# Layer 2 attention: half of the squares on GpSimd, the first eviction of the turned numerators on ScalarE; layer 0 attention: scores one unit ahead

### What is the reference?

```python
# layer 0: k_rec and v_rec come from a latent of 32 columns
scores = clip(nan_to_num(q @ k_rec.T * scale), -1e4, 1e4) * decay      # decay depends on |i - j|
attn = softmax(clip(nan_to_num(scores), -1e4, 1e4))
x = x + (attn @ v_rec) @ Wo
...
# layer 2: a window of its own for each query and head
c = tanh(mixed_q @ wfq + bfq + (mean(mixed_q) @ wfg + bfg))
P = sigmoid(sum(c * up)) * S
Z = sigmoid(sum(c * uz)) * S
G = -(j - P) ** 2 * 2.0 / Z ** 2                                       # [query, key]
probs = softmax(q @ k.T / sqrt(8) + G)
x = x + (probs @ v) @ wo + bo
```

### What does the change do?

`Attention` takes a number `lead`. Layer 0 gives 1: TensorE then issues the scores of unit `u + 1` in step `u`, ahead of the turning of unit `u - 3`; at the last step of a sequence it issues those of the next sequence's first unit, and waits for that sequence's operands there. Layer 2 gives none; there GpSimd makes the square of the second head of a pair in two operations of 128 x 256 (`iota * width + offset`, then times itself), each unit one step ahead, ScalarE makes that of the first head alone and does `take_turned`, and VectorE only `left_over`, which `A.vector` then puts ahead of the unit's additions and takes for unit `u - 4`.

```diff
-    def __init__(self, nc, m, name, weights_ready, raw, v_taken=2, pad=0):
+    def __init__(self, nc, m, name, weights_ready, raw, v_taken=2, pad=0, lead=0):
...
                 if each_unit is not None and step < UNITS:
-                    each_unit(b, step)
+                    each_unit(b, j, step)
...
+        def rows_ready(b):
+            for loaded in self.rows_loaded:
+                pe.wait_ge(loaded, 2 * 16 * (b + 1))
...
-            for loaded in self.rows_loaded:
-                pe.wait_ge(loaded, 2 * 16 * (b + 1))
+            if first:
+                rows_ready(b)
+                for u in range(self.lead):
+                    scores(b, j, u)
+            elif not self.lead:
+                rows_ready(b)
             for step in self.steps(last):
-                if step < UNITS:
-                    scores(b, j, step)
+                if step + self.lead < UNITS:
+                    scores(b, j, step + self.lead)
+                elif step < UNITS and not last:
+                    if step + self.lead == UNITS:
+                        rows_ready(b + 1)
+                    scores(b + 1, 1 - j, step + self.lead - UNITS)
...
-    A = Attention(nc, m, "a0", weights_ready, 3, v_taken=3)
+    A = Attention(nc, m, "a0", weights_ready, 3, v_taken=3, lead=1)
...
         @block.gpsimd
         def _(pool):
-            A.gpsimd(pool)
+            def squares(b, j, u):
+                qt, hp = divmod(u, PAIRS)
+                h = head_of(hp, 1)
+                pool.wait_ge(A.s_ready, UNITS * b + u - 1 + UNITS)
+                pool.sem_inc(A.pool_fence, 1)
+                pool.tensor_scalar(from_centre[:, u % 2, :], w["iota"][:, :], width[:, j, qt, h:h + 1], offset[:, j, qt, h:h + 1],
+                                   ALU.mult, ALU.add).then_inc(centred, 1)
+                pool.wait_ge(centred, UNITS * b + u + 1)
+                pool.sem_inc(A.pool_fence, 1)
+                pool.tensor_tensor(square[:, u % S_RING, 1, :], from_centre[:, u % 2, :], from_centre[:, u % 2, :],
+                                   ALU.mult).then_inc(pool_square_ready, 1)
...
+            A.gpsimd(pool, each_unit=each_unit)
...
                 act.wait_ge(window_ready, b + 1)
-                for e in range(2):
-                    h = head_of(hp, e)
-                    ins = act.activation(square[:, u % S_RING, e, :], w["iota"][:, :], ACT.Square,
-                                         scale=width[:, j, qt, h:h + 1], bias=offset[:, j, qt, h:h + 1])
-                ins.then_inc(square_ready, 1)
-
-            A.scalar(act, take_projections, -1.0, before, takes_turned=False)
+                h = head_of(hp, 0)
+                act.activation(square[:, u % S_RING, 0, :], w["iota"][:, :], ACT.Square,
+                               scale=width[:, j, qt, h:h + 1], bias=offset[:, j, qt, h:h + 1]).then_inc(square_ready, 1)
+
+            A.scalar(act, take_projections, -1.0, before)
...
                 dve.wait_ge(square_ready, U + 1)
+                dve.wait_ge(pool_square_ready, U + 1)
...
-            A.vector(dve, weigh, window, takes_turned=True)
+            A.vector(dve, weigh, window)
```

More of the change, by code:

```diff
@@ L243 @@
     RAW_AT, SPLIT_AT, ROWS_AT, LOAD_AT, PREPARE_AT = 1, 3, 7, 9, 9
-    def __init__(self, nc, m, name, weights_ready, raw, v_taken=2, pad=0):
+    def __init__(self, nc, m, name, weights_ready, raw, v_taken=2, pad=0, lead=0):
         self.nc, self.m, self.name, self.pad = nc, m, name, pad
         self.weights_ready = weights_ready
-        self.raw, self.v_taken = raw, v_taken
+        self.raw, self.v_taken, self.lead = raw, v_taken, lead
         self.proj_steps = raw
@@ L730, in _, with negate_top @@
             pool.sem_inc(A.s_ready, UNITS)
-            def negate_top(b, u):
+            def negate_top(b, j, u):
                 U, slot = UNITS * b + u, u % S_RING
@@ L829, in layer2_attention @@
     square = m.carve(S_RING, 2, SEQ)
-    const_ready, window_ready, square_ready, wchain = (A.sem(n) for n in ("const_ready", "window_ready", "square_ready", "wchain"))
+    from_centre = m.carve(2, SEQ)
+    const_ready, window_ready, square_ready, wchain, centred, pool_square_ready = (
+        A.sem(n) for n in ("const_ready", "window_ready", "square_ready", "wchain", "centred", "pool_square_ready"))
     scale = -1.0 / float(np.sqrt(np.float32(HD)))
@@ L835, in _, with each_unit @@
         def _(pool):
-            A.gpsimd(pool)
+            def squares(b, j, u):
[9 more added lines that the diff above has]
+                                   ALU.mult).then_inc(pool_square_ready, 1)
+            def each_unit(b, j, u):
+                if u == 0:
+                    pool.wait_ge(window_ready, b + 1)
+                    pool.sem_inc(A.pool_fence, 1)
+                for v in ([0, 1] if u == 0 else [u + 1] if u + 1 < UNITS else []):
+                    squares(b, j, v)
+            A.gpsimd(pool, each_unit=each_unit)
         @block.sync
```

### What did one profiled run look like?

How to read it: one execution, slowest core, us unless ns; L and a number is a source line. 1 busy time by engine, 2 the same in 40 slices (tenths; PEclk the granted TensorE clock), 3 DMA queues, 4 the chain that set the end, 5 groups by cost and what they waited for, 6 DMA issues and landing times. The chain is left out here.

```text
span 3565.3 us, 70512 instructions
## 1 busy us (share of the span) xinstructions
PE 2737.2 (77%) x17730; PEld 1978.2 (55%) x17730; DVE 2380.0 (67%) x8156; ACT 1817.9 (51%) x4276; POOL 1096.7 (31%) x1397
## 2 busy tenths in 40 slices
PE   4888888643766739999999578849688888889585
PEld 2555555432355626666666467734465566557585
DVE  5888888845454448888888722343588888888523
ACT  3666666503321138777777334423577777763121
POOL 2222222102115431111110271631555445520535
PEclk9965555555678955555555599969555555559698
DMA  3112211095006722111111177826455555546365
GB/s 84 37 35 44 44 35 35 18 421 247 0 31 179 196 60 46 36 36 36 36 36 36 64 212 196 226 75 273 109 137 134 134 132 135 127 113 101 119 185 154
DMA packets 499678, 388.29 MB, mean 109 GB/s; under 512 B 168150, under 2 KB 452412, under 8 KB 497492
## 3 DMA queue, kind: packets, MB, share of 16 engines
q1 hardware_dynamic: 485076, 356.11, 36.4%
q0 software_dynamic: 14336, 29.39, 2.8%
HBM read 183.70 MB, written 201.65 MB: 108 GB/s over the span
## 5 line engine op out<-in xcount | busy, mean ns | idle before, releaser
L552 ACT ACTIVATE scratch<-scratch 128x256 f32<-128x256 f32 x1536 | 695.9, 500 | 511.4 <-POOL scratch L736 223.5
L424 PE MATMUL bank<-ident,scratch 128*128 128x128 f32 x3072 | 829.3, 423 | 101.3 <-DVE scratch L620 84.7
L424 PEld LDWEIGHTS bank<-ident,scratch 128*128 128x128 f32 x3072 | 536.8, 212 | 414.3 <-ACT scratch L552 207.2
L620 DVE SCALAR_TENSOR_TENSOR scratch<-bank,scratch 128x512 f16<-128x512 f32 x768 | 524.2, 683 | 36.9 <-ACT scratch L560 23.9
L413 PE MATMUL bank<-keep 48*128 48x256 bf16 x1536 | 452.0, 396 | 65.8 <-issue 52.4
L443 PEld LDWEIGHTS bank<-scratch 128*128 128x128 f16 x6144 | 332.3, 113 | 111.9 <-DVE scratch L626 57.4
L560 ACT ACTIVATE scratch<-bank 128x512 f16<-128x512 f32 x512 | 297.9, 582 | 83.1 <-PE bank L424 68.4
L443 PE MATMUL bank<-scratch 128*128 128x27 bf16 (+1 forms) x6144 | 309.2, 186 | 40.2 <-DVE scratch L626 36.4
L2131 POOL DMA_INDIRECT scratch<-answers,scratch x224 | 211.9, 946 | 264.6 <-DMA answers<-scratch 176.0
L336 POOL CAST scratch<-scratch 128x512 bf16<-128x512 f32 x192 | 102.4, 534 | 579.6 <-ACT scratch L885 486.6
L909 ACT ACTIVATE scratch<-w_iota,scratch 128x256 f32<-128x256 f32 x512 | 275.2, 589 | 1.6 <-DVE scratch L937 1.6
(11 more groups left out here) (270 smaller groups left out, 4273.2 us busy)
## 6 DMA issues: line engine op xcount, KB each, us to landing
numerators<-scratch SPq DMA_DIRECT2D x256, 168.0 KB, 3.0
keep<-operand_rows SPq DMA_DIRECT2D x192, 192.0 KB, 4.3
arena<-in_experts SPq DMA_DIRECT2D x142, 256.0 KB
arena<-in_experts SPq DMA_DIRECT2D x107, 322.0 KB
relative_keys<-scratch SPq DMA_DIRECT2D x32, 832.0 KB, 3.5
dispatched<-arena SPq DMA_DIRECT2D x5, 5120.0 KB, 39.0
answers<-arena SPq DMA_DIRECT2D x5, 5120.0 KB, 100.1
operand_rows<-scratch SPq DMA_DIRECT2D x96, 192.0 KB, 2.1
```

The source lines that it names most:

```text
L424: ins = pe.transpose(self.b_tr[u % 2][:, (e * QT + kt) * P:(e * QT + kt + 1) * P], self.p[:, u % P_RING, e, self.pad + kt * P:self.pad + ( ...
L552: ins = act.activation(self.p[:, u % P_RING, e, self.numbers], self.s[:, u % S_RING, e, :], ACT.Exp, bias=self.ext[:, u % S_RING, e:e + 1] ...
L620: dve.scalar_tensor_tensor(self.pT[:, slot, 1, :], self.b_tr[u % 2][:, :], NUMERATOR_SCALE, self.pT[:, slot, 0, :], ALU.mult, ALU.subtract ...
```

### How fast was the old version?

| | us |
|---|---|
| time, median of 3 runs | 3547.79 (3541.09 to 3552.64) |
| the profiled execution: its time | 3567.13 |
| its span | 3565.3 |
| PE busy | 2737.2 (77%) |
| VectorE (DVE) busy | 2380.0 (67%) |
| ScalarE (ACT) busy | 1817.9 (51%) |
| GpSimd (POOL) busy | 1096.7 (31%) |

### What did the forecast say?

The prediction took TensorE, the fullest engine, as layer 2's bound, with its 53 us of idle time all that could be won. Layer 2's 30 us and layer 0's 15 gave 3548 - 30 - 15 = 3503 us, range 3465 to 3540.

### Did it help?

Run time went down by 2.5%.

The kernel after takes 3460.66 us in the median of 4 runs (3447.04 to 3467.27), the kernel before 3550.22 us in the same comparison. The ratio is 0.9749, with a 95% interval of 0.9725 to 0.9772, so the change saves 2.5%, about 89 us.

The account below looks back on a forecast made before the run.

Parts of the forecast that it names:

- TensorE's 53 us of idle time in layer 2 are what can be won, and 30 come back: Layer 2's attention: TensorE, busy 596.97 of 650 us, sets the pace nearly alone; 30 of its 53 idle us return.
- VectorE loses an eviction of 0.685 us in each unit, 175 us of work, and ScalarE stays level: Layer 2: 0.685 x 256 = 175 us leave VectorE; ScalarE swaps a 0.589 us square for a 0.581 us eviction.
- the turned numerators wait for VectorE: Layer 2: turned numerators wait in PSUM for VectorE; TensorE waits for VectorE's sums and additions, 17.1 us before value products.
- GpSimd takes at most 1.4 us a unit, and its squares are not waited for: Layer 2: GpSimd's two added operations cost at most 355 us on top of 92, inside 650; squares start early enough.
- The slower outcome that was named, GpSimd setting the pace: Layer 2: GpSimd over 2.7 us a unit or slowing VectorE's reads, about 3585 us; slower by over 0.3% had chance 0.09.
- Layer 0 gives only 15 us, as both engines are nearly full and the turning now stands behind the scores: Layer 0's attention: earlier scores hide projections behind the clip's 49.1 us wait, but TensorE and VectorE are nearly full; 15 us.

### Why was the prediction wrong?

The direction was right, the size was not: 45 us were forecast and 89 us came.

**Main cause of the outcome.** Layer 2's attention went at the pace of TensorE and VectorE waiting for each other, and the change made VectorE light: its busy time in a unit fell from 2.14 of 2.60 us to 1.60 of 2.29 us (layer 2 changed alone). That alone took the kernel's time to 0.9797 of before, some 72 us less, and layer 2 from 651.8 to 576.0 us. The number that shows the cause: with everything else of the change in layer 2 kept and one needless 0.69 us eviction of VectorE put in each unit, layer 2 took 637.4 us, and with a needless 0.82 us operation behind the additions 641.1 us. The granted clock in layer 2 was then 0.56 and 0.57, against 0.57 in the whole change, so the higher clock does not bring the gain by itself. By which wait VectorE's load costs time is not shown: with the needless operations TensorE's turning waited 33.9 and 28.9 us for VectorE's left-over, and in the kernel before only 0.9 us. Scores one unit ahead in layer 0, alone, are the rest, 0.9924 of before or some 27 us less.

**TensorE's 53 us of idle time in layer 2 are what can be won, and 30 come back.** This is the step that failed. The idle time did what was expected: from the first to the last addition it fell from 50.5 to 23.1 us, by 27. But the cap was wrong. TensorE's 596.97 us of busy time in 650 were taken as a floor, and busy time shrank too, from 602.06 to 567.27 us over that stretch, 35 us for the same instructions. In a unit, in the middle of the stage, that is 2.40 to 2.25 us, and 2.20 with layer 2 changed alone. In the eight kernels measured, which all give TensorE the same program in layer 2, it was 2.20 to 2.40 us. The Trainium skill, Perfetto Trace Analysis, in its note at the beginning on judging how close a kernel is to the roofline, calls matmul busy time a bad measure because matmuls are pipelined; the trace agrees, by these 35 us.

Part of the shrinking is the clock, which granted 0.53 of full speed over layer 2 before and 0.57 after. These are windows of the kernel after in layer 2, 10 us each; the share behind the five engines is the granted clock.

```profile
1340.00:1350.00 10.00, 8.76 (x89) 6.43 (x88) 7.50 (x27) 10.00 (x28) 7.75 (x13) 1.00 0.02 4
1390.00:1400.00 10.00, 10.00 (x74) 7.08 (x72) 7.22 (x30) 8.61 (x21) 6.99 (x14) 0.50 0.77 158
1460.00:1470.00 10.00, 8.04 (x84) 5.94 (x83) 8.30 (x30) 9.87 (x26) 9.08 (x15) 0.98 0.20 56
1500.00:1510.00 10.00, 10.00 (x67) 7.19 (x67) 6.08 (x23) 7.33 (x19) 6.98 (x11) 0.50 0.27 79
1660.00:1670.00 10.00, 10.00 (x74) 7.12 (x73) 7.21 (x28) 8.61 (x21) 6.92 (x13) 0.50 0.73 142
```

In the three of these windows at a granted clock of 0.50, which is 1.2 GHz, TensorE is busy for the whole 10 us and gets 67 to 74 matmuls done; in the two at 1.00 and 0.98, nearly all at 2.4 GHz, it does 84 to 89 in 8 to 9 us. From 1320 to 1860 us, 4 of 54 such windows stood above 0.9, and before, from 1360 to 1940 us, none of 58. Those four carried 348 matmuls in 34.1 us of busy time; at the 6.91 matmuls in a busy microsecond of the windows below 0.55 they would have taken 50 us. So I estimate their part at 16 of the 35 us. At the lower clock the gain was small: 6.76 matmuls in a busy microsecond before and 6.91 after, which I estimate at 9 us; the other 10 us are not placed. But with layer 2 changed alone the windows below 0.55 carried 7.21, and only 1 of 50 windows stood above 0.9, so busy time shrinks without the full clock too. That neighbouring matmuls overlap more where no wait stands between them would explain it, but is argued, not shown.

**VectorE loses an eviction of 0.685 us in each unit, 175 us of work, and ScalarE stays level.** Nearly right. ScalarE went from 514.91 to 500.60 us. VectorE's busy time fell by 137 us, from 541.54 to 404.49, and not by 175: in the kernel before, an eviction of 0.68 us starts 0.08 us before the operation ahead of it ends, and the next addition 0.08 us before the eviction ends, so about 0.53 us of it is VectorE's own. In 99 of the 256 units VectorE was the one that waited, 85.6 us in all, for TensorE's turning before it could evict; that the turned numerators wait for VectorE held for the other units at most. And each half of the exchange is worthless alone. With the eviction on ScalarE but both squares too, ScalarE was 92% busy and the kernel took 1.0040 of the time before; with the square on GpSimd but the eviction on VectorE, 1.0023. Why the latter is slightly slower than before, not equal, stays open.

**GpSimd takes at most 1.4 us a unit, and its squares are not waited for.** Right: 0.57 + 0.61 us, and VectorE's additions waited 5.0 us in all for them. The slower outcome that was named, GpSimd setting the pace, did not occur. From the view of the additions, kernel after:

```profile
  PE bank L413: 39.0, 29
  ACT scratch L941: 16.6, 9
  ACT scratch L564: 6.5, 11
  POOL scratch L859: 5.0, 10
```

**Layer 0 gives only 15 us, as both engines are nearly full and the turning now stands behind the scores.** Mechanism right, term too small: 20 us in the trace, 27 us (17 to 37) by the ratio of the kernel with that part alone. The clip's wait for scores went from 49.1 us in 560 to 7.3 us in 520. Here TensorE's busy time did not shrink (543.42 us before, 545.68 after, first to last clip); the gain is idle time of TensorE, 77 us before and 55 after.

**Left open.** Layer 2 took 589.6 us in the full change and 576.0 us when changed alone, at granted clocks of 0.57 and 0.59; one profile of each doesn't settle whether layer 0's part costs something there.

### What carries over to other kernels?

When two engines with 80 to 92% busy time hand a double-buffered bank back and forth in program order, the idle time of either need not be the limit of what can be won. Here, taking a quarter of the work off the lighter of them (layer 2 changed alone, 76 us) gave more than the whole idle time of the fuller (50 us). Don't read TensorE's busy time as its floor; divide it by the units of work and compare stretches. And count an exchange as one move: here work left VectorE only because another engine made room on ScalarE, and each half alone made the kernel 0.2 and 0.4% slower.

### What did the runs show of the hardware?

**GpSimd and VectorE slow each other in some pairs of operations only.** GpSimd's 128x256 multiply-and-add in layer 2 took 560 ns in the median, 717 at most, beside VectorE's usual operations of that stage, most of which read PSUM. In a kernel in which VectorE also multiplies two SBUF operands of 128x512 in each unit, it took 820 ns in the median and up to 1003, and that product, 687 ns in the median, took up to 1687. The view of one line, minimum, median and maximum in ns, first of layer 2 changed alone, then of the kernel with that product:

```profile
L855 POOL TENSOR_SCALAR scratch<-w_iota,scratch x256: 552/560/717, 1317.5 to 1899.7; 128x256 f32<-128x256 f32 x128
```
```profile
L857 POOL TENSOR_SCALAR scratch<-w_iota,scratch x256: 551/820/1003, 1312.0 to 1958.5; 128x256 f32<-128x256 f32 x128
```
```profile
L966 DVE TENSOR_TENSOR scratch<-w_decay x256: 681/687/1687, 1321.8 to 1962.6; 128x512 f32<-128x512 f32 x128
```

The Trainium skill, GPSIMD Engine Reference, section 8 (Key points), says that GpSimd shares its SBUF interfaces with VectorE, with contention for VectorE instructions that have two SBUF inputs or run in a 2-port mode; the trace agrees, with 820 against 560 ns.

**A granted clock of 1.00 did not always come with faster matmuls.** In layer 0, kernel before, the granted clock was 1.00 from 60 to 140 us, and the turning of 128x128 took 430 ns, no less than at 0.52, where it took 426 ns. That first stretch carried 56 matmuls in 10 us, the later one 62. The windows of the first and of a later stretch, and the group of the turning in 100 to 140 us and in 300 to 400 us:

```profile
60.00:140.00 80.00, 68.78 (x449) 44.62 (x449) 67.03 (x207) 48.54 (x108) 18.25 (x51) 1.00 0.20 41
...
300.00:400.00 100.00, 89.02 (x624) 59.50 (x621) 86.61 (x267) 61.29 (x137) 25.61 (x67) 0.52 0.23 47
```
```profile
L424 PE MATMUL bank<-ident,scratch 128*128 128x128 f32 x64 | 17.6, 430 | 2.3 <-DVE scratch L620 2.3
```
```profile
L424 PE MATMUL bank<-ident,scratch 128*128 128x128 f32 x165 | 45.0, 426 | 5.9 <-DVE scratch L620 5.9
```

In layer 2 the windows at 1.00 did carry more matmuls. So a difference of the granted clock alone is not yet a gain; the matmuls per microsecond have to be looked at beside it.
